# Two heads of a pair in 64 partitions each: row-tiled scores in a one-core mixture-of-experts and attention kernel

## The chip, the cores and the metric

The kernel runs on one core of a Trainium2 chip. The core has a matrix engine (TensorE, PE; its weight loads are listed as PEld), a vector engine (VectorE, DVE), a scalar engine (ScalarE, ACT), GpSimd (POOL) and SyncE (SP), which here only issues DMAs. The engines run their own instruction streams and meet at semaphores. The metric is the time of one execution on the device, in microseconds (us); lower is better.

## The reference

Four batches of 512 tokens of width 128 pass a Mamba block, a mixture of 8 experts (top 2), a gated FFN, the attention below, and the same FFN again, each with a normalised input and a residual. The change touches the attention and the work around its start.

```python
nh, hs, n_kvl = 16, 8, 64
k_eff = (W_dq.T @ W_uq.T @ W_uk).reshape(nh, hs, n_kvl)
v_eff = jnp.transpose((W_uv.T @ W_o.T).reshape(n_kvl, nh, hs), (1, 0, 2))
c_kv = x @ W_dkv.T
q = (x @ W_dq.T @ W_uq.T).reshape(B, T, nh, hs)
q_lat = jnp.einsum('bqhd,hdl->bhql', q, k_eff)
attn = jnp.einsum('bhql,bkl->bhqk', q_lat, c_kv) / sqrt(hs)
attn = jax.nn.softmax(jnp.where(causal, attn, -jnp.inf), axis=-1)
y = einsum('bhql,hld->bqhd', einsum('bhqk,bkl->bhql', attn, c_kv), v_eff)
```

The kernel folds the weights, so that each head has queries and keys of 8 numbers.

## The kernel before

**Stages.** The Mamba scan runs to about 313 us of the span. A loop over 46 expert blocks (`items`, with FFN tiles between some of them) runs to about 515 us. The attention with the first FFN's remainder follows to about 745 us, then the last FFN. One list of events, `in_moe`, says what each engine does besides block i: combine(b) adds gathered expert outputs to batch b, f_norm, f_normalise and f_turn prepare the FFN input, f_down and f_add finish the FFN, norm, normalise, turn, qk, qk_rest and vals prepare the attention of batch b. Each engine walks the same lists and takes the events that it has a part in, in that order, so what is late on one engine holds what stands behind it.

**Queries and keys.** A number of a query or key is split in three bf16 parts, and 7 products of parts give the score at near f32 precision: a head's rows are 7 x 8 = 56 (`QR`), and three more (`MR` = 59) take the row maximum's three parts against rows of ones. Heads are handled in pairs, r = 0 in partitions 0 to 63 and r = 1 in 64 to 127. `qq` holds the queries of both heads one above the other. `kz` holds the keys twice: in its slot for r the other head's 64 partitions are zero, so that a matmul over 128 partitions gives one head's scores. `clear_keys(b)` (POOL, L791) zeroes such a buffer and `place_zeros` (SP, L645) fills the spare query rows. There are three slots (`SL`) for four batches.

**Placing.** qk(b, w) (w = 0 queries, 1 keys) is one f32 matmul; ScalarE copies the first bf16 part (L979), VectorE forms the rest (L1373), POOL splits it (L815, L817). SyncE places the rows with 14 DMAs for each w (L656, `place`: 6 of part 0 after qk, 8 of parts 1 and 2 after qk_rest), 64 KB each.

**Attention.** `steps` runs over pairs a = 0 to 31 (batch b = a // 8, pair j = a % 8). For each pair, `maxima(b, j, n)` computes scores with queries as rows into PSUM banks 4 and 5 in turn, and VectorE reduces them to row maxima (L1383). It does so in 5 turns, of which the third holds both heads' 256 columns. Turn m needs turn m - 2 reduced. Six pairs later, `scores(c, q)` (two units c a pair, q = 0, 1) computes the scores of two heads with keys as rows, 128 to 512 columns by kt = c % 4, with a mask matmul of 128 columns for each head, into banks 0 to 3; ScalarE takes the exponential of both heads in one instruction (L1002); `values(c)` multiplies them by the values in four 32-column matmuls (f32), and after 4 units ScalarE copies the sums out (L1010). After half a batch, `split_max` (POOL, L826 to L829) splits the maxima, `place_max` turns them on TensorE (L1712), ScalarE copies them (L991) and issues two DMAs (L994) into the rows of `qq`; the first scores of that half wait for these.

**GpSimd besides.** It issues the indirect DMAs that store block outputs (L756), raises the variances to -1/2 for every normalisation (L735), which VectorE waits for before normalise and f_normalise, and adds attention outputs (L808).

**The start.** `ramp` puts the remaining combine, f_norm and FFN tiles into pairs 1 to 5; batch 1's norm, normalise, turn, qk and vals come out of `later` in pairs 0 to 3. SyncE fetches the expert outputs of batches 2 and 3 (`load_outputs`, L627) after the loop.

## Time and profile before

| | |
|---|---|
| Three runs | 789.94, 3284.54 and 3438.52 us (median 3284.54) |
| The profiled execution | 785.14 us |
| Its span, first to last instruction | 783.2 us, mean TensorE clock 0.932 |
| Expert loop, last part, 435 to 513 us | PE busy 77.50 of 78.00 us |
| Start of the attention, 513 to 571 us | PE 38.77, DVE 41.01 of 58.00 us |
| Pairs 8 to 31, 580 to 718.6 us | PE 124.02, DVE 99.31, ACT 77.37 of 138.60 us |
| Scores alone, 718.6 to 745 us | PE 22.69, ACT 19.84 of 26.40 us |

Busy time is the union of an engine's instructions; a matmul's record is longer than its pitch, since they overlap, so a busy TensorE isn't one at its peak. DMA issues of ScalarE (ACTq) aren't in its busy time. The chain names, from the last instruction back, what each step waited for.

### The profile page before, as it was taken

Reading aid. Unit: us, or ns where it says so; the run is one execution under the profiler, and the core shown is the slowest. Engines: PE = TensorE matmul, PEld = TensorE weight load, DVE = VectorE, ACT = ScalarE, POOL = GpSimd, SP = SyncE. Lnnn points to the kernel's source line nnn. Section 1 sums busy time; section 2 is a strip of 40 time slices with the busy share of each in tenths; the row PEclk is TensorE's granted clock in tenths of the full one; section 3 lists DMA queues with packets and bytes.
Section 4 is the critical chain, followed back from the end, with each engine's and each line's share of the span. In section 5 each row is a group of like instructions: output and inputs, shape, how many; then the busy total and the mean of one; then the engine's idle time right before and its main releaser. Section 6 shows DMA issues by size and latency. Waiting matters only on the chain.

```text
span 783.2 us, 10528 instructions
## 1 busy us (share of the span) xinstructions
PE 631.3 (81%) x3207; PEld 333.5 (43%) x3207; DVE 526.2 (67%) x1346; ACT 364.9 (47%) x621; POOL 317.0 (40%) x288
## 2 busy tenths in 40 slices
PE   1957787786377778798899999955899698998897
PEld 1412333352122233375566666732455344444455
DVE  6789999966999999434223634367677486786042
ACT  1546666434265666063444434311356364566721
POOL 5239878500599886124656312454002012101010
PEclk9978999998599999899999999975999799999999
DMA  6900000003000000300131101541504204200001
GB/s 153 343 0 2 0 0 1 0 0 108 3 17 20 15 0 0 79 11 35 42 106 42 63 15 27 82 93 28 68 12 62 43 3 61 38 3 1 2 15 40
DMA packets 31672, 32.04 MB, mean 41 GB/s; under 512 B 5394, under 2 KB 26914, under 8 KB 31362
## 3 DMA queue, kind: packets, MB, share of 16 engines
q1 hardware_dynamic: 26274, 25.45, 14.7%
q0 software_dynamic: 2496, 5.15, 1.9%
q10 hardware_dynamic: 2848, 0.78, 0.5%
q8 instruction: 27, 0.44, 0.2%
q14 instruction: 27, 0.22, 0.1%
HBM read 13.90 MB, written 9.25 MB: 30 GB/s over the span
## 4 chain that ended last, share of the span: by engine, by line
PE 40%; DVE 6%; ACT 4%; issue 4%; DMA 2%; another core or an unknown queue 2%; ACTq 1%; POOL 0%; DVEq 0%; POOLq 0%
PE ps L1462 35%; DVE arena L1383 3%; PE ps L1653 2%; DMA arena<-arena 2%; ACT arena L1002 2%; PE ps L1749 1%; ACTq L994 1%; DVE stats L1077 1%; DVE x L1323 1%; PE ps L1638 1%; PE ps L1756 0%; DVE nb L1090 0%; ACT arena L991 0%; ACT arena L1010 0%
## 5 line engine op out<-in xcount | busy, mean ns | idle before, releaser
L1462 PE MATMUL ps<-arena 128*128 (+12 forms) x1894 | 384.1, 394 | 74.3 <-DVE arena L1383 16.3
L1462 PEld LDWEIGHTS ps<-arena 128*128 128x128 f32 (+4 forms) x1894 | 166.9, 139 | 224.2 <-issue 106.5
L1462 PE MATMUL ps<-arena,ident 128*128 128x512 f32 x256 | 128.2, 634 | 44.9 <-DVE arena L1259 44.9
L1249 DVE TENSOR_TENSOR_SCAN arena<-ps,arena 128x512 f32<-128x512 f32 x128 | 148.4, 1207 | 5.3 <-ACT ps L942 3.1
L1383 DVE CUSTOM_DVE_ANT_0 arena<-ps,cmask 128x128 f32<-128x128 f32 (+3 forms) x256 | 115.0, 514 | 35.2 <-PE ps L1462 33.3
L771 POOL TENSOR_TENSOR arena<-arena 128x1024 f32<-128x1024 f32 x64 | 127.0, 1999 | 12.4 <-DVE arena L1249 4.5
L942 ACT ACTIVATE ps<-arena 128x512 f32<-128x512 f32 x128 | 88.4, 693 | 68.8 <-DVE arena L1249 68.8
L1002 ACT ACTIVATE arena<-ps 128x1024 f32<-128x1024 f32 (+3 forms) x128 | 85.1, 709 | 63.1 <-PE ps L1462 52.8
L1462 PEld LDWEIGHTS ps<-arena,ident 128*128 128x128 f32 x256 | 48.0, 199 | 105.7 <-DVE arena L1259 65.1
L756 POOL DMA_INDIRECT moe_out<-arena,xT x46 | 45.2, 982 | 97.1 <-DVE arena L1407 94.0
L1435 DVE TENSOR_TENSOR arena<-arena,ps 128x512 f32<-128x512 f32 x46 | 31.7, 689 | 69.0 <-PE ps L1462 44.0
L735 POOL TENSOR_TENSOR small<-small,neghalf 128x4 f32<-128x4 f32 (+1 forms) x18 | 22.2, 1235 | 109.5 <-DVE small L1339 65.2
L1259 DVE TENSOR_TENSOR arena<-arena,ps 128x1024 f32<-128x1024 f32 x49 | 58.7, 1199 | 0.2
L1048 ACT ACTIVATE arena<-ps 128x512 f32<-128x512 f32 x52 | 31.2, 599 | 53.8 <-PE ps L1462 48.7
L1041 ACT COPY arena<-ps 128x512 f32<-128x512 f32 x46 | 27.0, 588 | 35.9 <-PE ps L1653 32.2
L1415 DVE TENSOR_TENSOR arena<-arena,ps 128x512 f32<-128x512 f32 x18 | 12.4, 687 | 44.7 <-ACT arena L1022 28.1
L808 POOL TENSOR_TENSOR x<-x,arena 128x128 f32<-128x128 f32 x16 | 7.3, 457 | 85.4 <-DVE arena L1396 85.3
L933 ACT COPY arena<-ps 128x512 f32<-128x512 f32 x64 | 37.2, 583 | 8.4 <-PE ps L1462 8.1
L1407 DVE COPY arena<-ps 128x128 f32<-128x128 f32 x46 | 13.4, 290 | 39.0 <-PE ps L1462 22.8
L781 POOL TENSOR_TENSOR arena<-arena 128x1024 f32<-128x1024 f32 x15 | 30.0, 1997 | 16.2 <-DVE arena L1249 16.0
L748 POOL DMA_INDIRECT moe_rows<-nb,xT x32 | 31.7, 989 | 11.1 <-issue 6.9
L1462 PE MATMUL ps<-kmask,identb 128*128 128x128 bf16 x256 | 35.9, 223 | 0.0
(183 smaller groups left out, 667.7 us busy)
## 6 DMA issues: line engine op xcount, KB each, us to landing
arena<-arena SPq DMA_DIRECT2D x120, 64.0 KB
moe_rows<-arena SPq DMA_DIRECT2D x2, 1495.0 KB, 14.4
arena<-moe_rows SPq DMA_DIRECT2D x8, 325.0 KB, 5.0
arena<-in_L_attn_a_Wu SPq DMA_DIRECT2D x1, 2048.0 KB, 8.7
arena<-in_L_attn_a_Wg SPq DMA_DIRECT2D x1, 2048.0 KB, 8.3
arena<-moe_out SPq DMA_DIRECT2D x4, 512.0 KB, 4.7
x<-n_L_attn_a_hidden_states SPq DMA_DIRECT2D x4, 256.0 KB, 5.1
out<-x SPq DMA_DIRECT2D x4, 256.0 KB, 2.3
```

The lines of the kernel that those rows point to most:

```text
L748: G.indirect_dma_start(moe_rows[h], bass.IndirectOffsetOnAxis(ap=slotu[:, h, k, t:t + 1], axis=0), nbr[:, t // TB, t % TB, :], None).then_ ...
L756: G.indirect_dma_start(moe_out[h], bass.IndirectOffsetOnAxis(ap=target[:, h, k:k + 1], axis=0), yb[:, i % YR, :], None).then_inc(s_yst[i % ...
L771: G.tensor_tensor(dBx[:, g % RING, :, :], dx[:, :, cs], bs[:, g % BS, :].unsqueeze(1).to_broadcast([P, CT, L]), ALU.mult).then_inc(s_dbx, 1)
L933: S.copy(bs[:, g % BS, :], bank(4 + g % 2)).then_inc(s_bs, 1)
L942: S.activation(bank(6 + e), delta[:, e, c * L:c * L + L], ACT.Exp, scale=aneg[:, e, n:n + 1]).then_inc(s_da, 1)
L1002: S.activation(pt[:, c % 2, 2 * q:2 * q + 2, kt * P:L], ps[:, 2 * q:2 * q + 2, kt * P:L], ACT.Exp).then_inc(s_ex, 1)
L1048: S.activation(sg[:, m % 2, :], bank(m % 2), ACT.Silu, scale=1.0 if what[0] == "block" else DQ).then_inc(s_sg, 1)
L1249: V.tensor_tensor_scan(hst[:, g % STATES, e, :], bank(6 + e), dBx[:, g % RING, e, :], 0.0, ALU.mult, ALU.add).then_inc(s_scan, 1)
L1259: V.tensor_tensor(hC[:, k % SUMS, :, :], hst[:, g % STATES, :, :], bank(2 + g % 2).unsqueeze(1).to_broadcast([P, CT, L]), ALU.mult).then_i ...
L1383: last = V.tensor_tensor_reduce(out=junk[:, m % 2, col:col + w], in0=ps[:, 4 + m % 2, col:col + w], in1=cmask[:, L - w:L], scale=-1.0, sca ...
L1435: V.tensor_tensor(hs[:, i % 2, :], sg[:, m % 2, :], bank(2 + m % 2), ALU.mult).then_inc(s_hm, 1)
L1462: return T.matmul(o, l, rr, start=start, stop=stop)
```

## The change

Queries and keys of both heads lie in 64 partitions each, in one buffer per batch; matmuls of a head read 56 or 59 partitions of its half instead of all 128, and nothing has to be zero. The mask matmul, 128 columns over 128 partitions, becomes two over 64 partitions (64 and 128 columns) with `eyes`, two halves of an identity. Maxima have 6 turns, one head each. The buffers of batch 1 are free during the expert loop, so its norm, normalise, turn, qk(1, 0) and qk_rest(1, 0) move into blocks 37 to 45; f_down(1) and f_add(1) move from blocks 43 and 44 to 36 and 37, combine and the FFN tiles a block or more ahead. qk(1, 1) and vals(1) stay in pairs 0 and 1. Batch 3's preparation starts at pair 11 instead of 14 (it comes out of `later` with others). The keys of batches 1 to 3 are placed by DMAs that GpSimd issues, not SyncE. POOL's three clears of keys go, and its clear of the values of batch 3 moves into block 39.

```diff
-        turns = (((0, 0, 0), (0, 2, P)), ((1, 0, 0), (1, 2, P)), ((0, 1, 0), (1, 1, 2 * P)), ((0, 3, 0),), ((1, 3, 0),))
+        turns = (((0, 0, 0), (0, 2, P)), ((1, 0, 0), (1, 2, P)), ((0, 1, 0),), ((1, 1, 0),), ((0, 3, 0),), ((1, 3, 0),))
...
-                   (0, "use", "maxima", 1, "maxima", "values", "short"))
+                   (0, "use", "maxima", 1, "maxima", "values", "maxima", "short"))
-        ramp = {(1, 1): [("combine", 2), ("f_norm", 0, 2)], ...
+        ramp = {(0, 0): [("qk", 1, 1)], (0, 1): [("qk_rest", 1, 1)], (1, 0): [("vals", 1)], (1, 1): [("combine", 2), ("f_norm", 0, 2)], ...
-            for n in range(1, NB):
-                if a == max(0, PAIRS * n - 10):
+            for n in range(2, NB):
+                if a == (6, 11)[n - 2]:
...
-                  27: [("combine", 0), ("f_norm", 0, 0)], 28: [("f_normalise", 0, 0)], 29: [("f_turn", 0, 0)],
-                  30: [("combine", 1), ("f_norm", 0, 1)], 31: [("f_normalise", 0, 1)], 33: [("f_turn", 0, 1)],
-                  34: [("f_down", 0)], 35: [("f_add", 0), ("norm", 0)], 36: [("normalise", 0)], 37: [("turn", 0)],
+                  26: [("combine", 0), ("f_norm", 0, 0)], 27: [("f_normalise", 0, 0)],
+                  28: [("f_turn", 0, 0), ("combine", 1), ("f_norm", 0, 1)], 29: [("f_normalise", 0, 1)], 30: [("f_turn", 0, 1)],
+                  32: [("f_down", 0)], 33: [("f_add", 0), ("norm", 0)], 34: [("normalise", 0)], 35: [("turn", 0)],
+                  36: [("f_down", 1)], 37: [("f_add", 1), ("norm", 1)], 38: [("qk", 0, 0), ("normalise", 1)],
...
-                  43: [("f_down", 1)], 44: [("f_add", 1)]}
+                  43: [("turn", 1)], 44: [("qk", 1, 0)], 45: [("qk_rest", 1, 0)]}
...
+            def place_keys(b, parts):
+                for n, part in enumerate(K_PARTS):
+                    if part in parts:
+                        for r in range(2):
+                            rows = slice(64 * r + HS * n, 64 * r + HS * n + HS)
+                            pool.dma_start(kz[b][rows, :, :], qp[64 * r:64 * r + 64, 1, part, :]).then_inc(s_qk[b][1], 16)
+            def first_keys(b, w):
+                if w and b:
+                    pool.wait_ge(s_qh, 2 * b + 2)
+                    place_keys(b, (0,))
...
                 G.tensor_tensor(qp[:, w, 2, :], qr[:, w, :], qp[:, w, 1, :], ALU.subtract).then_inc(s_qp, 1)
+                if w and b:
+                    pool.wait_ge(s_qp, 2 * n + 2)
+                    place_keys(b, (1, 2))
...
-                    last = mm(ps[:, 4 + m % 2, col:col + w], qq[:, b % SL, j, qt * P:qt * P + P],
-                              kz[:, kslot(b), r, j, 0:w])
+                    rows = slice(64 * r, 64 * r + QR)
+                    last = mm(ps[:, 4 + m % 2, col:col + w], qq[b][rows, j, qt * P:qt * P + P], kz[b][rows, j, 0:w])
...
+                half = P // 2
                 for r in range(2):
-                    mm(ps[:, 2 * q + r, kt * P:L], kz[:, kslot(b), r, 2 * u + q, kt * P:kt * P + P],
-                       qq[:, b % SL, 2 * u + q, kt * P:L], stop=False)
+                    rows = slice(64 * r, 64 * r + MR)
+                    mm(ps[:, 2 * q + r, kt * P:L], kz[b][rows, 2 * u + q, kt * P:kt * P + P],
+                       qq[b][rows, 2 * u + q, kt * P:L], stop=False)
                 for r in range(2):
-                    last = mm(ps[:, 2 * q + r, kt * P:kt * P + P], identb[:], kmask[:], start=False)
+                    rows = slice(64 * r, 64 * r + 64)
+                    mm(ps[:, 2 * q + r, kt * P:kt * P + half], eyes[rows, 1:3, :].rearrange("p a c -> p (a c)"),
+                       kmask[rows, 1, :], start=False, stop=False)
+                for r in range(2):
+                    rows = slice(64 * r, 64 * r + 64)
+                    last = mm(ps[:, 2 * q + r, kt * P:kt * P + P], eyes[rows, 0:2, :].rearrange("p a c -> p (a c)"),
+                              kmask[rows, :, :].rearrange("p a c -> p (a c)"), start=False)
                 last.then_inc(s_s2, 1)
```

TensorE, half of a steady pair (maxima and scores of a unit with 512 columns), before: the names `arena` are `kz` and `qq`, and the 32x128 rows are values.

```order
L1462 MATMUL ps<-arena 128x128
L1462 MATMUL ps<-arena 128x384
L1462 MATMUL ps<-arena 128x512 x2
L1462 MATMUL ps<-kmask,identb 128x128 x2
L1462 MATMUL ps<-arena 128x128
L1462 MATMUL ps<-arena 128x384
L1462 MATMUL ps<-arena 128x512 x2
L1462 MATMUL ps<-kmask,identb 128x128 x2
L1462 MATMUL ps<-arena 128x256 x2
L1462 MATMUL ps<-arena 32x128 x4
```

After, in a pair of the same shape:

```order
L1464 MATMUL ps<-arena 128x128
L1464 MATMUL ps<-arena 128x384
L1464 MATMUL ps<-arena 128x512 x2
L1464 MATMUL ps<-kmask,arena 128x64 x2
L1464 MATMUL ps<-kmask,arena 128x128 x2
L1464 MATMUL ps<-arena 128x128
L1464 MATMUL ps<-arena 128x384
L1464 MATMUL ps<-arena 128x512 x2
L1464 MATMUL ps<-kmask,arena 128x64 x2
L1464 MATMUL ps<-kmask,arena 128x128 x2
L1464 MATMUL ps<-arena 128x256
L1464 MATMUL ps<-arena 32x128 x4
```

Each pair of mask matmuls has become two pairs, and the turn with both heads (128x256 x2) is split; the other 256 columns are a turn of their own further down.

GpSimd, from the split of batch 3's queries (L815, L817) over split_max (L826 to L829) and the split of the keys to the next normalisation's power (L735), before:

```order
L815 CAST arena<-arena 128x512 [waits q_rows_placed2,rest_ready]
L817 TENSOR_TENSOR arena<-arena 128x512 [waits parts_ready]
L826 CAST arena<-arena 128x8x4 [waits max_transposed,row_max_ready]
L827 TENSOR_TENSOR arena<-arena 128x8x4 [waits pool_chain]
L828 CAST arena<-arena 128x8x4 [waits pool_chain]
L829 TENSOR_TENSOR arena<-arena 128x8x4 [waits pool_chain]
L815 CAST arena<-arena 128x512 [waits k_rows_placed2,rest_ready]
L817 TENSOR_TENSOR arena<-arena 128x512 [waits parts_ready]
L735 TENSOR_TENSOR small<-small,neghalf 128x4 [waits variance_ready]
L808 TENSOR_TENSOR x<-x,arena 128x128 [waits attn_divided] x3
```

After (L819 and L821 are the split, L807 the placing of keys, L725 the power, now of f_norm(1, 0)):

```order
L819 CAST arena<-arena 128x512 [waits q_rows_placed2,rest_ready]
L821 TENSOR_TENSOR arena<-arena 128x512 [waits parts_ready]
L807 DMA arena<-arena 8x8x512 [waits first_part_ready]
L807 DMA arena<-arena 8x8x512 x5
L819 CAST arena<-arena 128x512 [waits k_rows_placed2,rest_ready]
L821 TENSOR_TENSOR arena<-arena 128x512 [waits parts_ready]
L807 DMA arena<-arena 8x8x512 [waits parts_ready]
L807 DMA arena<-arena 8x8x512 x7
L725 TENSOR_TENSOR small<-small,neghalf 128x4 [waits variance_ready]
```

The two lists are of the same stretch of work: fourteen DMA issues (6 of the first part, 8 of the others) now stand around the split of the keys and ahead of the power; fourteen for batch 1 stand ahead of f_norm(0, 2)'s power for batch 1, and fourteen for batch 2 ahead of norm(3)'s power and split_max(1, 0). The split_max that stood between the splits follows the power now.

SyncE at the end of the expert loop, before (L656 places queries or keys, L627 fetches the expert outputs of batches 2 and 3, L637 places ones, L645 zeros):

```order
L656 DMA arena<-arena 8x8x512 [waits first_part_ready]
L656 DMA arena<-arena 8x8x512 x5
L656 DMA arena<-arena 8x8x512 [waits parts_ready]
L656 DMA arena<-arena 8x8x512 x7
L627 DMA arena<-moe_out 128x4x256 [waits block_output_stored2,block_output_stored3,block_output_stored1,block_output_stored0] x2
L637 DMA arena<-arena 3x8x512 [waits key_rows_cleared,one_and_zero_rows_ready]
L637 DMA arena<-arena 3x8x512
L645 DMA arena<-arena 8x8x512 x2
L656 DMA arena<-arena 8x8x512 [waits first_part_ready]
```

After (L642 places, L624 fetches, L633 places ones):

```order
L642 DMA arena<-arena 8x8x512 [waits first_part_ready]
L642 DMA arena<-arena 8x8x512 x5
L642 DMA arena<-arena 8x8x512 [waits parts_ready]
L642 DMA arena<-arena 8x8x512 x7
L642 DMA arena<-arena 8x8x512 [waits first_part_ready]
L642 DMA arena<-arena 8x8x512 x5
L642 DMA arena<-arena 8x8x512 [waits parts_ready]
L642 DMA arena<-arena 8x8x512 x7
L624 DMA arena<-moe_out 128x4x256 [waits block_output_stored2,block_output_stored3,block_output_stored1,block_output_stored0] x2
L633 DMA arena<-arena 3x8x512 [waits one_rows_ready]
```

The placing of batch 1's queries has moved from behind the fetch to ahead of it, and the placing of zeros is gone.

## Rows read from the trace of the kernel before

**Rows 1.** Windows: busy us (count) of PE, PEld, DVE, ACT, POOL; clock, DMA share, GB/s.

```profile
435.00:513.00 78.00, 77.50 (x410) 52.20 (x408) 34.85 (x100) 33.28 (x65) 25.11 (x26) 1.00 0.22 39
513.00:571.00 58.00, 38.77 (x164) 21.00 (x165) 41.01 (x164) 8.96 (x14) 18.25 (x17) 0.76 0.37 62
...
580.00:718.60 138.60, 124.02 (x1066) 62.28 (x1065) 99.31 (x449) 77.37 (x124) 20.57 (x46) 0.95 0.21 30
718.60:745.00 26.40, 22.69 (x220) 11.13 (x219) 3.10 (x17) 19.84 (x31) 2.36 (x6) 1.00 0.00 2
```

**Rows 2.** Windows of VectorE's maxima alone (L1383): busy us (count), clock, DMA share, GB/s.

```profile
580.00:718.60 138.60, 85.36 (x384) 0.95 0.21 30
```

**Rows 3.** Timeline, ScalarE, around a place_max: start us, us, what, [idle <-releaser].

```profile
702.45 0.57 ACT L991 COPY arena<-ps 24x512 bf16<-24x512 bf16 x1 [0.22 <-PE ps L1712]
703.05 1.47 ACTq L994 DMA_DIRECT2D arena<-arena  x2
704.63 1.96 ACT L1002 ACTIVATE arena<-ps 128x512 f32<-128x512 f32 x4 [1.61 <-issue]
707.91 1.03 ACT L1002 ACTIVATE arena<-ps 128x1024 f32<-128x1024 f32 x1 [1.33 <-PE ps L1462]
```

**Rows 4.** Timeline, TensorE, masks and maxima of a pair.

```profile
698.78 0.28 PE L1462 MATMUL ps<-kmask,identb 128*128 128x128 bf16 x2
698.89 1.17 PE L1462 MATMUL ps<-arena 128*128 128x256 bf16 x12
```

**Rows 5.** Chain that ended last, around 606 us: start us, us, what.

```profile
606.67 8.39 DMA arena<-arena
```

**Rows 6.** The same chain around 656 us.

```profile
656.78 7.09 DMA arena<-arena
```

**Rows 7.** Windows after SyncE's last issue for batch 0, columns as in rows 1.

```profile
505.90:515.20 9.30, 8.07 (x51) 5.90 (x49) 3.15 (x7) 2.96 (x5) 2.90 (x3) 1.00 0.54 79
515.20:517.50 2.30, 1.24 (x7) 0.49 (x7) 1.77 (x11) 0.00 (x0) 2.27 (x2) 1.00 0.08 29
```

**Rows 8.** Timeline, SyncE's own DMA issues: first start, us to the end of the last, count.

```profile
485.49 20.35 SPq L656 DMA_DIRECT2D arena<-arena  x28
517.52 0.92 SPq L627 DMA_DIRECT2D arena<-moe_out  x2
```

**Rows 9.** DMA issues, 415 to 440 us: count, KB each, median us from issue to landing.

```profile
arena<-moe_out SPq DMA_DIRECT2D x2, 512.0 KB, 4.7
```

**Rows 10.** Timeline, GpSimd in the expert loop: an indirect DMA issued back to back.

```profile
366.40 0.96 POOL L748 DMA_INDIRECT moe_rows<-nb,xT  x1 [0.30 <-issue]
```

**Rows 11.** Groups by form, GpSimd from 505 to 783 us: busy us, mean ns of one.

```profile
L735 POOL TENSOR_TENSOR small<-small,neghalf 128x4 f32<-128x4 f32 x9 | 9.1, 1017 | 59.4 <-DVE small L1339 59.2
...
L817 POOL TENSOR_TENSOR arena<-arena 128x512 bf16<-128x512 f32 x6 | 6.9, 1156 | 0.5
...
L815 POOL CAST arena<-arena 128x512 bf16<-128x512 f32 x6 | 3.7, 610 | 19.3 <-DVE arena L1373 19.3
```

**Rows 12.** Timeline, VectorE at the start of the attention.

```profile
519.12 2.60 DVE L1339 TENSOR_SCALAR small<-mv 128x4 f32<-128x4 f32 x1
...
526.87 2.31 DVE L1323 SCALAR_TENSOR_TENSOR x<-arena,xT,x 128x128 f32<-128x128 f32 x8
...
549.66 1.11 DVE L1090 TENSOR_SCALAR nb<-x,mv,small 128x128 f32<-128x128 f32 x4
```

**Rows 13.** Timeline, VectorE in the expert loop, blocks 26 and 27.

```profile
432.71 0.69 DVE L1435 TENSOR_TENSOR arena<-arena,ps 128x512 f32<-128x512 f32 x1 [1.48 <-issue]
...
434.30 2.30 DVE L1323 SCALAR_TENSOR_TENSOR x<-arena,xT,x 128x128 f32<-128x128 f32 x8
...
438.07 0.69 DVE L1435 TENSOR_TENSOR arena<-arena,ps 128x512 f32<-128x512 f32 x1
```

**Rows 14.** Timeline, TensorE in the expert loop: qk(0, 0), f_down(1).

```profile
483.82 1.02 PE L1462 MATMUL ps<-arena,wqq 128*128 128x512 f32 x2
...
502.22 2.84 PE L1462 MATMUL ps<-wdT,arena 128*128 128x128 f32 x24
```

More of the change, by code:

```diff
@@ L233, in build, with head_rows @@
         rs = carve([TB, NH])
+        eyes = carve([3, P // 2], BF16)
+        assert at[0] <= moe_from - NB * L
+        NTOK = HB * L
+        at[0] = moe_from
+        xh = carve([2, P])
+        yb = carve([YR, D])
+        moe_bufs = at[0]
+        xg0 = carve([NBLK, NROW])
+        xg1 = carve([NBLK, NROW])
+        sg = carve([2, FF])
+        hs = carve([2, FF])
+        hT = carve([2, FT * P])
+        gt = carve([2, TB, 2, D])
+        xg = (xg0, xg1)
+        def head_rows():
+            return carve([NH // 2, L], BF16)
+        first_rows = head_rows(), head_rows()
+        VALUES_AT = HIDDEN_AT - 2 * L - NB * TB * NH * 32
+        assert at[0] <= VALUES_AT
+        at[0] = moe_bufs
+        q1, q2, k2, k3 = (head_rows() for _ in range(4))
         yn = carve([TB, D])
-        assert at[0] <= 11 * 1024 - SPARE
-        at[0] = 11 * 1024 - SPARE
-        kz = carve([SL, 2, NH // 2, L], BF16)
+        k1 = gt[:, :, :, :, :].rearrange("p b j k d -> p (b j k d)").bitcast(BF16).rearrange("p (j l) -> p j l", l=L)
+        q3 = h2T[:, :, :].rearrange("p b l -> p (b l)").bitcast(BF16).rearrange("p (j l) -> p j l", l=L)
+        qq, kz = (first_rows[0], q1, q2, q3), (first_rows[1], k1, k2, k3)
+        at[0] = VALUES_AT
         vv = carve([NB, TB, NH, 32])
         fsg = carve([2, L])
-        assert at[0] <= HIDDEN_AT
-        at[0] = HIDDEN_AT
+        assert at[0] == HIDDEN_AT
         fhh = carve([2, HT, L])
@@ L306, in build @@
         s_aexp = sem("exp_A_ready")
-        s_ones = [sem(f"ones_placed{b}") for b in range(SL)]
+        s_ones = [sem(f"ones_placed{b}") for b in range(NB)]
         s_vpad = sem("value_padding_ready")
-        s_rows = sem("one_and_zero_rows_ready")
-        s_kz = sem("key_rows_cleared")
+        s_rows = sem("one_rows_ready")
         s_rs = sem("reciprocal_sum_ready")
@@ L378, in build @@
         s_qk = [[sem(f"{w}_rows_placed{b}") for w in "qk"] for b in range(NB)]
-        s_qz = [sem(f"q_zeros_placed{b}") for b in range(NB)]
         s_vv = sem("v_ready")
@@ L673, in _ @@
             place_ones(0)
-            place_zeros(0)
             load_outputs(0)
@@ L681, in _ @@
             load_outputs(3)
+            for b in range(1, NB):
+                place_ones(b)
             attend(parts, steps)
@@ L817, in split_qk @@
                 G.tensor_tensor(qp[:, w, 2, :], qr[:, w, :], qp[:, w, 1, :], ALU.subtract).then_inc(s_qp, 1)
+                if w and b:
+                    pool.wait_ge(s_qp, 2 * n + 2)
+                    place_keys(b, (1, 2))
             def split_max(b, q):
```

97 lines of the change are left out of this document (31 added, 66 removed).

## The prediction

> **What bounds the kernel now.** Read the windows by stage first [rows 1]. In the last part of the expert loop TensorE is busy in 77.5 of 78 us: what is added to it there costs its full time. In pairs 8 to 31 (580 to 718.6 us, 24 pairs) TensorE is busy in 124.0 of 138.6 us, 5.17 a pair, VectorE in 99.3 (4.14 a pair, of which its maxima are 85.36 / 24 = 3.56 [rows 2]) and ScalarE in 77.4 (3.2 a pair). TensorE is the nearest to a bound, with about 1 us a pair above VectorE. The timeline of ScalarE around a place_max shows the second limit [rows 3]: copy 0.57, two DMA issues 1.47, then the exponentials, with 1.61 and 1.33 us idle at that place. Third, the chain that ended last holds two long DMAs, the maxima's of a half batch, of 8.39 and 7.09 us [rows 5, 6]: SyncE's 28 placings of a batch lie in the queues ahead of them, at 20.35 / 28 = 0.73 us each to issue [rows 8]. Such waits stand in pairs 14 and 22, where batches 2 and 3 are prepared. Without them a pair would take (138.6 - 12.8) / 24 = 5.24 us (the 12.8 is worked out below). When the exponentials are all that is left (718.6 to 745), ScalarE is busy in 19.8 of 26.4 us and TensorE in 22.7 [rows 1].
>
> The start of the attention (513 to 571) is bound by neither engine alone: TensorE 38.8 and VectorE 41.0 of 58 us at a granted clock of 0.76 [rows 1]. It follows two things: the landing of batch 0's keys (DMA share 0.54 until 515.2, then 0.08 [rows 7]) and the chain through combine(2) on VectorE at 526.87 to the normalisation of the FFN input at 549.66 [rows 12].
>
> **The change, part by part** (span; each time is an estimate from the rows named).
>
> *Start of the attention.* combine(0) goes a block up, ahead of a product that ran at 432.71; with its statistics it takes 438.07 - 434.30 = 3.8 us, and 1.48 us were idle ahead of that product [rows 13]. That is 0 to 2.3 late; I take 0.9, since half of the eight operations can fit the gap. f_down(1), 2.84 us of TensorE, now stands ahead of qk(0, w) [rows 14], so batch 0's rows are placed 2.84 + 0.9 = 3.7 later, and the first maxima start at 515.3 + 3.7 = 519. turn(1) and qk(1, 0) (1.02 and less [rows 14]) add to TensorE's loop, whose end moves to about 516, ahead of 519: hidden. The key and zero fills of GpSimd go; they had stretched an operation of VectorE on 128x4 numbers to 2.60 us [rows 12]. Against this stand 14 placings of batch 1's queries that SyncE now issues ahead of the fetch of the expert outputs of batches 2 and 3, which it issued at 517.52 [rows 8]. 14 x 0.73 = 10.2, and a fetch lands 4.7 after its issue [rows 9]: 532.4, or 533.5 with the loop's lateness. combine(2) started at 526.87, so it is 5.5 to 7 late. Batch 1's normalisation, turn and queries no longer stand in pairs 0 to 3 (3.3 us of VectorE, from the same operations of batch 0) and the two fills' stretches of about 2 us go, so f_normalise(0, 3) comes at about 550.3 instead of 549.66: +0.6. Pairs 6 and 7 gain 1.0 by the cadence below. Together **-0.4**; bounds -5 (the fetch not delayed) and +5 (nothing given back).
>
> *Late maxima.* GpSimd takes 14 of the 28 placings of a batch, and the rest has gone before the maxima's DMA. A prompt landing costs no more than the idle 1.33 us of rows 3, so 8.39 + 7.09 - 2 x 1.33 = **-12.8** [rows 3, 5, 6]. The keys' bytes are the same, but spread in time by GpSimd's issues. Bounds -15.5 and -6 (one of the two stays late).
>
> *Cadence.* Two masks of 128 columns have a pitch of 0.11 [rows 4] (0.055 each) at the high clock. A score of 512 columns is then 4 x 0.055 = 0.22, the mean one (320 columns) 0.14. If the two heads of a (c, q) run in different halves of the array side by side, one score of the two is hidden, 0.14, and the masks take 0.08 for 64 + 128 columns instead of 0.11: 0.17 for each of 4 (c, q) of a pair, 0.7. Maxima of two heads stand in different turns and gain nothing; the sixth turn costs a semaphore more. Not all arrives: the floors of VectorE (4.14) and of ScalarE with its issues (3.2 + 1.47 / 2 = 4.0 [rows 1, 3]) lie near 5.24 - 0.7 = 4.54. I take 0.5 a pair, 24 x 0.5 = **-12**; bounds 0 (neither concurrency nor shorter waits) and -17 (all 0.7).
>
> *GpSimd's queue.* Let d be the time that GpSimd is held by one placing. No such DMA is in the trace. SyncE's is 0.73 [rows 8]; an indirect DMA back to back is 0.96 + 0.30 = 1.26 [rows 10]; it computes its addresses from a table, which a plain one doesn't, so I take 0.8, nearer to the first. A batch's 14 stand around a split (0.61 + 1.16 [rows 11]) and ahead of a power (1.02 [rows 11]). Pairs are 4.7 us long now. Batch 2: from qk(2, 1), end of pair 9, to place_max(1, 0), end of pair 12, are 3 pairs, 14.2 us; GpSimd needs 14 d + 2.8 + split_max (four short operations, 2.5 with their waits): stall 14 d - 8.9, 2.3 us at 0.8. Batch 3: from qk(3, 1), end of pair 17, to f_normalise(1, 0), middle of pair 19, are 7.0 us; GpSimd needs 14 d + 2.8 + 1.4 (hand-overs with VectorE): stall 14 d - 2.8 = 8.4 us. VectorE then stands before f_normalise, its maxima behind it, TensorE after two turns. Batch 1: placings end at 522 + 14 d + 2.8 = 536, the power is wanted at about 539 behind combine(2): none. Together **+10.8** (2.4 + 8.4).
>
> *Scores alone.* ScalarE's 19.84 and one pair of issues, 21.3, are the floor of these 26.4 us [rows 1, 3]; TensorE's saving brings half of the 5.1: **-2.5**, bounds 0 and -5.
>
> The sum: -0.4 - 12.8 - 12 + 10.8 - 2.5 = -16.9. The profiled execution has a span of 783.2 us and took 785.14, 1.9 more: 783.2 - 16.9 + 1.9 = 768.2. The median of the three runs shown, 3284.54, is of another level, which nothing in the trace explains; the forecast is for the level of the profiled execution and of the run at 789.94.
>
> **Two rules beside it.** Rows 4 show one load and one matmul of 128 columns in 0.055 us, whatever the 128 rows hold. The Trainium skill ("TensorE: Matmul & The Clock Gate", LDWEIGHTS) says that a weight load's time follows its columns and not its contraction rows, so half as many partitions are not a shorter load; and it says that loads overlap running matmuls when their row groups differ. By the first alone the cadence term would be nearer to 0 and by the second near -17; the rival "loads bound" carries the first. The Trainium skill ("SBUF — State Buffer", on structural stalls) also says that a DMA which GpSimd describes, about 620 ns alone, takes about 3100 ns when a VectorE copy holds the shared port. By 0.62 the queue's term would be +6; by 3.1 it would be +100, but the row shows an indirect DMA at 0.96 with VectorE working between [rows 10], and VectorE's maxima read from PSUM. The rival "slow issues" has its mechanism.
>
> **The rivals.**
> *Cheap issues*: d at or below 0.5. place_max(1, 0) waits for nothing, and f_normalise(1, 0) for 14 d - 2.8 = 4.2 at most: 757 to 762; take 760. [...] Against: GpSimd's own 0.96.
> *Loads bound*: a (c, q) has six loads and matmuls instead of four, 6 x 0.055 = 0.33 as the floor of a 128-column unit, where before it was 0.22. Short units lose 0.11, long ones gain 0.14: the cadence gives -3 and not -12: 777.
> *No gain from TensorE*: the heads overlap, but VectorE's 4.14 and ScalarE's issues keep the pace, with gaps as now (5.24 against 4.14): 768.2 + 12 - 2 = 778.
> *Slow issues* (the other side): d at 1.26 or more, since GpSimd writes what SyncE's ring does not. At 1.26: 8.8 + 14.8 + 3.4 (now batch 1's power is late too) = 27.0 instead of 10.8: 784. It decides from d = 1.28 on: slower than before; slower by 2% (800.8) needs a total of 43.4, and 28 d - 11.7 + 14 d - 14.2 gives that at d = 1.65. The place is VectorE before f_normalise(1, 0) and TensorE before place_max(1, 0). For it: VectorE is busy 72% there and may hold GpSimd's issues up. Against: rows 10.
> *Starved start*: combine(2) 7 us late is not given back: 768.2 + 5 = 773.
>
> **How the numbers follow.** The forecast 0.40 (its own range 761 to 775), cheap issues 0.18 (752 to 763), loads bound or no gain 0.20 (774 to 782), slow issues 0.17 (782 and above, 0.12 of it above 801), starved start 0.05. The range, 753 to 788, leaves out 0.03 below and 0.15 above. A measurement of this kernel can tell about 2% from no change, 15.7 us: faster is below 769.4. That takes 0.50: cheap issues whole, 0.29 of the forecast's 0.40, 0.03 of the rest. Slower by 2%: 0.12. The remaining 0.38 is within 2%.
>
> **What would show it.** In the changed kernel's profile: no DMA over 3 us in the chain at the maxima of pairs 12 and 20; GpSimd's placings with a pitch of 0.8; an idle stretch of 8 us on VectorE ahead of f_normalise(1, 0) that is ended by GpSimd's power, and one of 2 us on TensorE ahead of place_max(1, 0); pairs of 4.7 us without them, scores of two heads that start within 0.05 us of each other; first maxima at 519; combine(2) at 533.5. It would be wrong if the pitch of the placings is over 1.2, if pairs keep 5.2, or if the rows of batch 0 land much later than 519.

## Result and profile after

The changed kernel isn't faster. Against the kernel before its time has the ratio 1.007, with a 95% interval of 1.004 to 1.010: some 5 us more where 17 less were forecast, and outside the range of 753 to 788. This ratio leaves out executions more than 1.5% above a kernel's fastest, which are 15 of the changed kernel's 28 (they spread from 788 to 806 us, one of 2050 aside); over all 28 the medians are 800.49 and 788.21 us, 12.3 apart. The execution that was profiled, 799.18 us, is the longest of those compared and lies close to that median. So the 14.2 us that its span has more than that of before (797.4 against 783.2) are more than the ratio says; the places are read from it, and the sizes are taken from runs with one thing changed.

| us of the span | before | after | difference |
|---|---|---|---|
| First maxima (VectorE) | 515.7 | 523.3 | +7.5 |
| Maxima of pairs 0 to 7, first to last | 64.2 | 73.9 | +9.7 |
| Maxima of pairs 8 to 31 | 138.6 | 135.5 | -3.1 |
| Last maximum to the end | 64.6 | 64.7 | +0.1 |

The windows of the changed kernel (columns as in rows 1) with the same stages, cut where its own maxima stand:

```profile
523.25:597.13 73.88, 46.58 (x235) 21.25 (x237) 44.95 (x192) 13.07 (x21) 13.69 (x23) 0.73 0.29 41
597.13:732.66 135.53, 113.96 (x1261) 53.62 (x1259) 99.41 (x451) 76.88 (x124) 36.41 (x74) 0.95 0.20 30
732.66:758.80 26.14, 20.79 (x267) 9.31 (x264) 3.01 (x17) 19.86 (x32) 2.35 (x6) 0.93 0.01 2
```

Against rows 1 TensorE is busy 114.0 us in pairs 8 to 31 instead of 124.0: the row tiles are there. But the span of these pairs falls by 3.1 us only, and the maxima's own busy time is as it was (85.54 against 85.36 [rows 2]). In pairs 0 to 7 TensorE's mean granted clock is 0.73, in the last window 0.93 where it was 1.00 before.

The chain that ended last at the start of the attention:

```profile
518.30 1.00 POOL moe_out L746
...
519.61 9.72 DMA moe_out<-arena,xT
...
529.39 11.88 DMA arena<-moe_out
...
541.29 1.15 DVE x L1325 x4
```

Neither TensorE nor VectorE is in it for 22 us. GpSimd issues the last store of a block's output at 519.61; it lands 9.72 us later. In the kernel before it was issued at 515.23, and the fetch behind it followed at 517.52 [rows 8], 2.3 us later. Only when the stores have landed may SyncE issue the fetch of batches 2 and 3, and that takes 11.88 us to land. combine(2) starts at 541.29, not at 526.87 [rows 12] and not at 533.5 as forecast. The timeline of SyncE shows what lies in the queues ahead of both (L642 places, L624 fetches):

```profile
490.42 33.36 SPq L642 DMA_DIRECT2D arena<-arena  x42
529.39 0.93 SPq L624 DMA_DIRECT2D arena<-moe_out  x2
530.36 4.55 SPq L633 DMA_DIRECT2D arena<-arena  x6
```

In two windows of this stretch (columns as in rows 1) the DMA share is 0.63 and then 1.07, so the DMA engines are busy all the time; TensorE, busy for 5.08 of the second window's 12.30 us, has a granted clock of 0.50 in it, its lower level:

```profile
521.00:523.00 2.00, 0.38 (x4) 0.17 (x4) 0.00 (x0) 0.00 (x0) 0.00 (x0) 0.64 0.63 89
529.00:541.30 12.30, 5.08 (x18) 2.35 (x16) 3.73 (x18) 0.58 (x1) 8.11 (x14) 0.50 1.07 142
```

GpSimd's placings, and VectorE before f_normalise(1, 0), both in their timelines (pair 19):

```profile
653.16 3.39 POOL L807 DMA_DIRECT2D arena<-arena  x6 [0.84 <-ACT arena L981]
...
658.71 0.58 POOL L807 DMA_DIRECT2D arena<-arena  x1 [0.30 <-POOL arena L821]
659.64 3.89 POOL L807 DMA_DIRECT2D arena<-arena  x7 [0.35 <-issue]
663.55 1.04 POOL L725 TENSOR_TENSOR small<-small,neghalf 128x4 f32<-128x4 f32 x1
```

```profile
658.04 0.08 DVE L1385 DVE_READ_ACCUMULATOR2_ANT arena<- 128x1 f32 x1
...
664.70 1.12 DVE L1092 TENSOR_SCALAR nb<-x,mv,small 128x128 f32<-128x128 f32 x4 [3.41 <-POOL small L725]
```

Six placings take 3.39 us and seven 3.89: 0.56 each, not 0.8. VectorE stands 3.41 us for GpSimd's power. Under VectorE's statistics at 658 to 659.5 one issue came 0.35 late; no more is seen of a port held by VectorE. The +100 us that the prediction worked out from the Trainium skill ("SBUF — State Buffer", on structural stalls) don't arise here.

The row tiles themselves, in TensorE's timeline of a steady pair: the two heads' scores start together (x2 in 0.34 us for 2 x 384 columns, where the kernel before starts them 0.17 apart), and the four masks take 0.25. One turn of maxima (56x512) stands ahead of the values, the sixth behind them:

```profile
713.99 0.34 PE L1464 MATMUL ps<-arena 59*128 59x384 bf16 x2 [0.21 <-ACT arena L1004]
714.16 0.25 PE L1464 MATMUL ps<-kmask,arena 64*128 64x64 bf16 x4
714.25 1.69 PE L1464 MATMUL ps<-arena 56*128 56x512 bf16 x10
```

ScalarE around the place_max has not changed (1.61 and 1.38 idle, as 1.61 and 1.33 in rows 3).

### The profile page after: what moved, and what is told of

The parts are those of the page before. It is cut to its first block, busy times and chain, and to the rows that moved or that the text cites. A ratio compares the mean times of both kernels' runs of the same rounds, so it can differ in the third digit from the quotient of the medians.

```text
span 797.4 us, 11068 instructions
## 1 busy us (share of the span) xinstructions
PE 621.9 (78%) x3463; PEld 321.0 (40%) x3463; DVE 525.2 (66%) x1346; ACT 363.9 (46%) x621; POOL 330.8 (41%) x331
## 4 chain that ended last, share of the span: by engine, by line
PE 34%; issue 6%; DVE 6%; ACT 5%; DMA 3%; POOL 3%; another core or an unknown queue 2%; ACTq 1%; DVEq 0%; POOLq 0%; SPq 0%
PE ps L1464 29%; ACT arena L1004 3%; DVE arena L1385 2%; PE ps L1655 2%; DMA arena<-moe_out 1%; DMA moe_out<-arena,xT 1%; PE ps L1757 1%; ACTq L996 1%; POOL arena L807 1%; POOL moe_out L746 1%; DVE nb L1092 1%; PE ps L1764 1%; DVE x L1325 1%; PE ps L1640 1%
## 5 line engine op out<-in xcount | busy, mean ns | idle before, releaser
L1464 PE MATMUL ps<-arena 128*128 (+15 forms) x1894 | 366.3, 399 | 94.9 <-DVE arena L1385 36.9
L1464 PEld LDWEIGHTS ps<-arena 128*128 128x128 f32 (+5 forms) x1894 | 156.7, 137 | 262.2 <-issue 112.8
L1385 DVE CUSTOM_DVE_ANT_0 arena<-ps,cmask 128x128 f32<-128x128 f32 (+3 forms) x256 | 112.7, 488 | 34.3 <-PE ps L1464 33.6
L725 POOL TENSOR_TENSOR small<-small,neghalf 128x4 f32<-128x4 f32 (+1 forms) x18 | 22.3, 1240 | 106.2 <-DVE small L1341 61.9
L1464 PE MATMUL ps<-kmask,arena 64*128 64x64 bf16 (+1 forms) x512 | 41.8, 207 | 0.0
## 6 DMA issues: line engine op xcount, KB each, us to landing
arena<-moe_out SPq DMA_DIRECT2D x4, 512.0 KB, 11.9
```

Source lines behind the costliest of these rows:

```text
L1385: last = V.tensor_tensor_reduce(out=junk[:, m % 2, col:col + w], in0=ps[:, 4 + m % 2, col:col + w], in1=cmask[:, L - w:L], scale=-1.0, sca ...
L1464: return T.matmul(o, l, rr, start=start, stop=stop)
```

## The experiments

**Where the start goes.** First SyncE's order alone.

```diff
             for i in range(2 * NBLK):
-                attend(parts, in_moe.get(i, []))
+                attend(parts, [e for e in in_moe.get(i, []) if e[1:] != (1, 0)])
             load_outputs(2)
             load_outputs(3)
+            place_first(1, 0)
+            place_rest(1, 0)
```

> The changed kernel, but SyncE issues the 14 placings of batch 1's queries after the fetch of the expert outputs of batches 2 and 3, not ahead of it. Theory A (these placings hold up the last stores of block outputs and the fetch behind them in the DMA queues): the fetch is issued at about 521 instead of 529.4 and lands by 527, combine(2) starts at about 531 instead of 541.3, and the time falls by 8 to 12 us against the changed kernel, to within 3 us of the kernel before or below it. Theory B (the start is late because the loop itself ends later, by f_down(1), turn(1) and qk(1, 0) ahead of batch 0's rows): the fetch may move, but the first pairs don't, and the time falls by less than 3 us.

Measured: ratio 1.0141 [1.0095, 1.0186], median 796.15 us. The profiled execution began its first maxima 2.6 us later than the changed kernel's, and its expert loop stands 2 us later at the first store and 3 at the last, which the edit can't have caused. The last store and the fetch, in the kernel before, the changed one and this run:

```profile
515.23 0.97 POOL L756 DMA_INDIRECT moe_out<-arena,xT  x1 [0.76 <-DVE arena L1407]
...
519.61 0.97 POOL L746 DMA_INDIRECT moe_out<-arena,xT  x1 [0.30 <-issue]
...
522.75 0.97 POOL L748 DMA_INDIRECT moe_out<-arena,xT  x1 [0.30 <-issue]
525.83 0.93 SPq L624 DMA_DIRECT2D arena<-moe_out  x2
```

From the last store's issue to the fetch's it is 3.1 us here, 9.8 in the changed kernel and 2.3 before; the fetch itself lands after 5.2 us (median of the two) and not 11.9 or more. Within the start, pairs 0 to 7 took 68.6 us instead of 73.9, -5.3, and pair 2, which holds combine(2), 9.9 instead of 16.7. So the fetch was late because of the placings, as theory A has it. The time of an execution doesn't show the gain: its ratio is above the changed kernel's 1.007, its median 4.3 us below that of all the changed kernel's executions. The mechanism is shown by the trace alone.

> As the run before, and GpSimd splits batch 1's queries after the last two stores of block outputs, not between them (1.9 us of work). If the last stores gate the fetch, the fetch and combine(2) come another 1 to 2 us earlier and the time falls by as much; if the fetch is no longer what the first pairs wait for, nothing moves (under 1 us).

```diff
-                attend(parts, in_moe.get(i, []))
+                attend(parts, [e for e in in_moe.get(i, []) if e != ("qk_rest", 1, 0)])
             put_block(2 * NBLK - 2)
             put_block(2 * NBLK - 1)
+            split_qk(1, 0)
```

Measured: ratio 1.0076 [1.0028, 1.0123], median 795.75. The last store's issue is at 518.44 (519.61 in the changed kernel), the fetch at 522.21 (529.39), combine(2) at 533.73 (541.29), and the maxima of pair 7 end 7.3 us earlier. The split's own place gives combine(2) nothing: counted from the store of block 30, which neither edit touches, the last store comes 0.8 us earlier than in the run before, and combine(2) 74.4 us after it in both; in both it follows VectorE's own maxima and no longer the fetch. The chain now shows what is next:

```profile
511.79 9.80 DMA arena<-arena
...
521.83 0.64 PE ps L1467 x4
522.47 0.77 DVE arena L1388 x4
```

The first maxima wait for batch 0's last placing, which was 9.8 us in the queues. That 533.73 is near the 533.5 of the forecast is chance: it was reached only after the order was changed, and behind another wait.

**What row tiles and turns are worth.** The kernel before, with one thing of the change each.

```diff
-        turns = (..., ((0, 1, 0), (1, 1, 2 * P)), ...)
+        turns = (..., ((0, 1, 0),), ((1, 1, 0),), ...)
-                   (0, "use", "maxima", 1, "maxima", "values", "short"))
+                   (0, "use", "maxima", 1, "maxima", "values", "maxima", "short"))
```

> The kernel before with the sixth turn alone (the 256 columns of the second head in a turn of their own, matmuls over 128 partitions as before). If the sixth turn costs a hand-over of 0.2 to 0.4 us a pair, the time rises by 5 to 9 us and the difference to the run before is what row tiles give; if it costs nothing, the time is within 2 us of the kernel before.

Measured: ratio 1.0199 [1.0154, 1.0244]. The sixth turn alone makes the kernel before some 2% slower. Windows of its pairs 0 to 7 and 8 to 31:

```profile
518.76:587.76 69.00, 45.54 (x222) 24.26 (x225) 50.40 (x207) 14.51 (x23) 17.82 (x17) 0.80 0.30 49
587.76:734.10 146.34, 127.14 (x1052) 64.46 (x1068) 100.38 (x452) 76.80 (x124) 20.64 (x46) 0.93 0.21 28
```

Pairs 8 to 31 take 146.3 us and not 138.6, +7.7 or 0.32 a pair; pairs 0 to 7 take 69.0 and not 64.2, +4.8. TensorE and VectorE have the same work as before: what is new is one more hand-over from TensorE to VectorE and back. Not all of the 0.32 need be the hand-over's own: pairs 14 and 22, with their late maxima, hold 3.6 of the 7.7 us, and in pairs 24 to 31, where the granted clock is 1.00 in both kernels, the difference is 1.5 us, 0.19 a pair.

> The kernel before, with nothing of its order or placing changed; only maxima and scores read 56 or 59 partitions of their head's half (so that the two heads of a unit can run side by side), in six turns, since two row tiles may not write one bank at a time. The masks stay two matmuls over 128 partitions. Theory C (row tiles shorten the pairs by 0.5 us, the changed kernel loses this elsewhere): pairs 8 to 31 shorten by 8 to 12 us and the time is 776 to 780. Theory D (VectorE, ScalarE and the hand-overs set the pace, TensorE's saving falls into its own waits): pairs 8 to 31 shorten by less than 4 us and the time is within 4 us of the kernel before.

```diff
+                    rows = slice(64 * r, 64 * r + MR)
-                    mm(ps[:, 2 * q + r, kt * P:L], kz[:, kslot(b), r, 2 * u + q, kt * P:kt * P + P],
-                       qq[:, b % SL, 2 * u + q, kt * P:L], stop=False)
+                    mm(ps[:, 2 * q + r, kt * P:L], kz[rows, kslot(b), r, 2 * u + q, kt * P:kt * P + P],
+                       qq[rows, b % SL, 2 * u + q, kt * P:L], stop=False)
```

Measured: ratio 1.0499 [1.0438, 1.056], far from both theories. Three windows of its pairs:

```profile
650.00:690.00 40.00, 34.91 (x268) 13.10 (x267) 26.75 (x123) 21.48 (x35) 6.42 (x10) 0.91 0.30 40
698.00:730.00 32.00, 32.00 (x168) 9.43 (x167) 16.38 (x73) 12.42 (x19) 2.85 (x7) 0.50 0.01 2
730.00:740.00 10.00, 8.69 (x77) 3.29 (x73) 7.43 (x34) 5.26 (x9) 0.92 (x4) 0.96 0.00 0
```

From 683 to 730 us the granted clock is 0.50, the lower of the two levels (1.2 GHz), most of it while TensorE is busy without a break; as it fell, TensorE stood for 3.61 us, until 684.85, for the late maxima of pair 22. Pairs 23 to 26 take 7.8 to 9.4 us there. Against the run with six turns alone pairs 8 to 31 take 22.8 us more in the two traces, and 20.3 of them are in the pairs with a low clock (22 to 27, 30 and 31); the mean granted clock is lower in each of its four executions (0.884 to 0.902 against 0.922 to 0.926). At the high clock its pairs are no shorter than that run's (pair 28: 5.01 against 5.07; pair 29: 5.33 against 5.19; pairs 8 to 21 together 86.9 against 84.4). So most of the loss of 25 us goes with the clock, and the row tiles gain nothing in it although they are there. The masks' run below shows a reason.

**Five turns.** The kernel never lets two row tiles write one bank at a time (no run here tries it), hence six turns. But the 256 columns of one head of two neighbouring pairs can share one:

```diff
+        TURNS = 5
+        def head_turn(j, n):
+            if n == 2:
+                return tuple((j % 2, 1, 2 * P * k, j - j % 2 + k) for k in range(2))
+            return tuple((n % 2 if n < 2 else n - 3,) + rest + (j,) for rest in (((0, 0), (2, P)) if n < 2 else ((3, 0),)))
```

> The changed kernel with five turns a pair: the 256-column maxima of one head of two neighbouring pairs share a turn (pair j even: head 0 of j and j + 1; odd: head 1 of j - 1 and j), so no two row tiles write one bank at a time. Theory C (row tiles save TensorE time that reaches the pairs, and the sixth turn takes it back; by the run with six turns alone it costs 0.32 us a pair in pairs 8 to 31 and 4.8 us in pairs 1 to 7): the maxima end 10 to 13 us earlier and the time is 787 to 790 where the changed kernel has 799. Theory D (what row tiles save is lost at each passage between tiles of 64 and of 128 rows, and turns don't matter here): under 3 us.

Measured: ratio 0.9930 [0.9885, 0.9975], median 784.15: as theory C has it, and 0.7% below the kernel before. Windows of pairs 0 to 7 and 8 to 31:

```profile
523.96:591.44 67.48, 43.38 (x237) 20.32 (x238) 44.77 (x193) 13.42 (x21) 13.73 (x23) 0.73 0.31 45
591.44:719.49 128.05, 105.77 (x1258) 51.30 (x1257) 97.62 (x452) 76.57 (x124) 36.56 (x74) 0.96 0.20 32
```

128.05 us and not 135.5 (-7.5, the same as the +7.7 of the sixth turn in the kernel before), and 67.5 and not 73.9 (-6.4). Pairs 24 to 31, at a granted clock of 1.00 in both, take 38.5 and not 41.0.

> The run before it, with batch 1's queries placed after the fetch and split after the last stores. If the fetch's delay and the sixth turn add up, another 5 to 8 us come off: 780 to 784, below the kernel before. If the fetch no longer sets the start once the turns are fewer, less than 3 us.

Both edits together: ratio 0.9817 [0.9751, 0.9883], median 778.38. Pairs 0 to 7 take 61.5 us, another -6.0, and the median is 5.8 below that of five turns alone. The two add up.

**GpSimd's placings.** The other half of the change's placing is undone.

```diff
             def place_rest(b, w):
-                if w and b:
-                    return
...
-                if w and b:
-                    pool.wait_ge(s_qp, 2 * n + 2)
-                    place_keys(b, (1, 2))
```

> The changed kernel with all 28 placings of a batch issued by SyncE again; GpSimd issues none. The 3.41 us that VectorE stood before f_normalise(1, 0) in pair 19 should go, and the DMAs of the maxima should be late again where they stand behind 28 placings. With batch 3 prepared at pairs 17 and 18 and its maxima placed in pair 20, two pairs later: if the lateness comes back it costs 4 to 9 us in pairs 12 and 20 (time 800 to 805); if the earlier start of batch 3 alone had cured it, the time falls by about 3 to 5 us (794 to 796).

Measured: ratio 1.0111 [1.0072, 1.0150], median 797.58. Pair 19 takes 6.4 us instead of 9.4: the stand is gone. In its place the chain has these two again:

```profile
624.85 5.82 DMA arena<-arena
...
674.68 4.71 DMA arena<-arena
```

Pairs 14 and 22 take 9.8 and 9.4 us (6.6 and 7.5 in the changed kernel, 13.9 and 10.4 before). So GpSimd's placings cost 3.0 us in pair 19 and save 3.2 + 1.9 in the two others. In the time this doesn't show: the interval overlaps that of the changed kernel. My expectation named the wrong pairs (12 and 20, where place_max stands): the wait comes two pairs later, with the scores that need the rows.

> The second run of this call with the keys placed by SyncE as in the third. Its difference to the second run should be that of the third to the changed kernel: -5 to +6 us, so 775 to 790.

Measured: ratio 0.9889 [0.9848, 0.9929], median 781.85: on the side of GpSimd's placings again, though the intervals of the two overlap. With five turns both sides are larger: pairs 19 and 20 take 9.4 us instead of 14.9, so GpSimd's queue costs 5.6 there, and pairs 14, 15, 22 and 23 take 35.7 instead of 25.6, so the late maxima would cost 10.1.

> The run with five turns and the fetch first, and one empty place between f_norm(1, 0) and f_normalise(1, 0), so that VectorE wants the power half a pair (2.4 us) later. If the stand of 3.4 us before f_normalise is GpSimd's queue of placings, pair 19 (9.89 us) shortens by 2 to 2.5 and so does the time; if it waits on something that moves along, nothing.

```diff
-  later += [("f_norm", 1, o), ("f_normalise", 1, o), ("f_turn", 1, o)]
+  later += [("f_norm", 1, o)] + [None] * (o == 0) + [("f_normalise", 1, o), ("f_turn", 1, o)]
```

Measured: ratio 0.9908 [0.9870, 0.9945], median 779.75. VectorE's wait for the power falls from 4.05 to 2.38 us; pairs 19 and 20 together take 13.0 instead of 14.9. The mechanism is seen in the trace; the time doesn't show it, the interval lies above that of the run it was made from and overlaps it.

> The run before it, and the two DMAs of a half batch's maxima (8 half batches) are issued by SyncE, not by ScalarE, which then goes from its copy to the next exponentials. If ScalarE's 1.47 us of issuing paces the pairs with a place_max, up to 0.5 to 1.5 us come off each of 8: 4 to 10 us in all. If TensorE's order or VectorE paces them, under 2 us.

```diff
+            def send_max(b, q):
+                sp.wait_ge(s_mr, 2 * b + q + 1)
+                for r in range(2):
+                    sp.dma_start(qq[b][...], mrow[...]).then_inc(s_mp[b][q], 16)
```

Measured: ratio 0.9837 [0.9791, 0.9883], median 775.21. In pair 28 ScalarE starts its next exponentials 0.02 us after the copy, where it had issued for 1.48; pairs 24 to 31 take 40.9 us and not 41.6. That is under 1 us for two place_max, the low end of what was expected. What takes up the rest of the time freed wasn't looked into.

**The masks.** In the run with five turns and the fetch first, the masks are again two matmuls over 128 partitions.

```diff
-                for r in range(2):
-                    rows = slice(64 * r, 64 * r + 64)
-                    mm(... eyes[rows, 1:3, :] ..., kmask[rows, 1, :], start=False, stop=False)
...
+                for r in range(2):
+                    last = mm(ps[:, 2 * q + r, kt * P:kt * P + P], identb[:], kmask[:], start=False)
```

> The run with five turns and the fetch first, and the masks as before the change: two matmuls of 128 columns over 128 partitions for each (c, q) instead of four over 64. Theory E (a passage between tiles of 64 and of 128 rows holds the next weight load until the last matmul has almost ended, about 0.1 us and an exposed load of 0.1 each): two passages more for each of 4 (c, q) make a pair 0.5 to 1 us longer than the 4.6 to 5.5 of that run, pairs 8 to 31 take 140 to 155 us instead of 131.9 and the time rises by 10 to 25. Theory F (what made the kernel before slow with row tiles was something else, its late DMAs or its clock): one mask pair less shortens a pair, and the time is the same or up to 3 us less.

Measured: ratio 1.0195 [1.0111, 1.0280]. Its four executions take 793.53 to 807.11 us, those of the run with masks as row tiles 770.58 to 780.19. In the two traces (spans of 791.8 and 778.4) pairs 8 to 31 take 140.1 us and not 131.9, although the mean granted clock in them is 0.95 and not 0.91. Pairs 24 to 31 of the kernel before, of the run with five turns and of this one, at a clock of 1.00 in all three (columns as in rows 1):

```profile
676.50:718.60 42.10, 38.55 (x355) 19.51 (x353) 33.57 (x155) 25.03 (x40) 4.70 (x13) 1.00 0.01 3
...
681.00:719.50 38.50, 32.41 (x414) 15.68 (x412) 31.79 (x152) 24.47 (x39) 4.73 (x13) 1.00 0.01 3
...
684.50:726.70 42.20, 39.46 (x350) 15.03 (x349) 32.59 (x149) 24.92 (x39) 4.68 (x13) 1.00 0.01 3
```

With the old masks the row tiles of the scores give nothing (42.2 against 42.1); with the masks tiled too they give 3.6 us, 0.45 a pair. TensorE's timeline in a pair:

```profile
701.00 0.28 PE L1468 MATMUL ps<-kmask,identb 128*128 128x128 bf16 x2
701.21 0.50 PE L1468 MATMUL ps<-arena 56*128 56x128 bf16 x4
701.64 0.28 PE L1468 MATMUL ps<-kmask,identb 128*128 128x128 bf16 x2
701.86 1.33 PE L1468 MATMUL ps<-arena 56*128 56x256 bf16 x12
```

Between 701.21 and 701.86 four matmuls of the heads and two masks take 0.65 us. The masks start at 701.64, when the 0.50 of the four is all but over (701.71), and the next four start at 701.86, when the masks' 0.28 is (701.92): each passage between tiles of 64 and of 128 rows starts 0.07 us before the end of what runs, where the second mask starts 0.16 before the end of the first. The weight loads aren't drawn ahead either: the mask's starts together with it at 701.64, where that of the last 256-column matmul of the heads starts 0.16 before it. In the run with masks as row tiles the same work (pair 28) takes 3.62 us a pair, here 4.28. The Trainium skill ("TensorEngine Tiling (Array Packing)", Key Properties) says that a change of tiling mode drains the engine; the trace agrees: from two scores of 384 columns to what follows their masks it is 0.49 us here and 0.26 in the other run, 0.22 for a pair of passages, and over the four pairs of passages of pair 28 it is 0.17 on the mean. This explains why row tiles gained nothing in the kernel before with its old masks, and it is what the change's four small mask matmuls are for.

**Batch 0's rows first.**

```diff
-                  36: [("f_down", 1)], 37: [("f_add", 1), ("norm", 1)], 38: [("qk", 0, 0), ("normalise", 1)],
-                  39: [("qk_rest", 0, 0)], 40: [("qk", 0, 1)], 41: [("qk_rest", 0, 1)], 42: [("vals", 0)],
+                  36: [("qk", 0, 0)], 37: [("qk_rest", 0, 0)], 38: [("qk", 0, 1)], 39: [("qk_rest", 0, 1)],
+                  40: [("vals", 0), ("f_down", 1)], 41: [("f_add", 1), ("norm", 1)], 42: [("normalise", 1)],
```

> The run with the gap and with SyncE's maxima, and in the expert loop batch 0's queries and keys come two blocks earlier (blocks 36 to 39), ahead of f_down(1), f_add(1), norm(1) and normalise(1), which go to blocks 40 to 42. If the landing of batch 0's rows at 521 to 526, some 3 to 5 us after the loop's last matmul, is what the first maxima wait for, they start at 517 to 519, about when the loop ends, and the time falls by 3 to 6 us (770 to 772 against a kernel before at 786 to 788). If the fetch of outputs 2 and 3, which doesn't move, sets the start anyway, pair 2 takes longer by as much and the time is the same.

Measured: ratio 0.9853 [0.9804, 0.9903], median 776.98, the same as the run it was made from. The first maxima no longer follow a DMA but TensorE's own work, and start at 521.0, in an execution of span 774.7. Nothing that the time can tell came of it. In the trace, counted from the store of block 30, the first maxima come 1.8 us earlier than in the run it was made from (61.4 against 63.2), and the maxima of pair 7 end 3.5 earlier; then pairs 8 to 31 take 130.5 us instead of 127.6 at a mean granted clock of 0.92 instead of 0.93, and most of the gain is gone. Why they do stays open.

The versions with five turns and the fetch first (0.9817, 0.9837 and 0.9853) can't be told from each other; each takes 1.5 to 2% less than the kernel before.

## Why the prediction was wrong

Two terms failed, each by some 17 us: the cadence of the pairs and the start.

**The cadence, the first step that failed.** The forecast was -12 in pairs 8 to 31, "the sixth turn costs a semaphore more". Row tiles do overlap, one score hidden and the masks at 0.25 for four. With five turns pairs 24 to 31 take 38.5 us, 0.45 a pair less than the 42.1 of before, close to the 0.5 taken; but the twelve pairs from 8 to 23 that hold no long wait gain nothing (+0.7 in all), so the row tiles give -2.9, not -12. And the sixth turn adds 0.31 to 0.32 a pair: 7.5 us in pairs 8 to 31, and another 4.8 to 6.4 in pairs 0 to 7. For pairs 8 to 31 alone the term is +4.6 and not -12. Why the pairs with other work beside them gain nothing wasn't tried apart; the change also moved that work (batch 3's preparation starts at pair 11, not 14), so these twelve pairs don't hold the same things as before, and -2.9 is what is left over, not a measurement of row tiles alone. TensorE's saving was priced, the hand-over to VectorE through two banks wasn't. How it costs its time is argued and not shown: with "turn m needs turn m - 2" and the values (about 1 us) ahead of the last turn, VectorE stands whenever a turn comes late. The saving itself hangs on the masks: with them over 128 partitions it is gone. The prediction priced the smaller masks as 0.03 us less work and not as passages saved.

**The start, the second.** Forecast -0.4, measured +17.2 in the profiled execution. The delay of the fetch was named, and put at 5.5 to 7 us after 526.87; it was 14.4. What was missed is that the fetch waits for the last stores, and that the last of these takes 9.72 us to land while the placings are under way, instead of 2.3; and that the fetch then takes 11.88 us and not the 4.7 of rows 9. Placing the queries behind the fetch gives back 5 to 7 us. The other part is the sixth turn's 6.4 in pairs 0 to 7, which the term left out. The first maxima start 4.2 us later than the 519 forecast. The executions' own shift explains 0.9 of it: the loop's first store stands at 339.6 us instead of 338.7. From that store to the first maxima it is 177.0 us before and 183.7 in the changed kernel (181.2 to 185.3 in the runs made from it), so +6.6 where 3.7 were reckoned. SyncE's placings begin 4.0 later by this count, near the 3.7, but the 28 of batch 0 take longer to issue: 22.31 us in the two runs where they stand alone, instead of 20.35.

**Late maxima.** Right, and nearly in size: with five turns pairs 14 and 22 take 7.2 and 5.7 us instead of 13.9 and 10.4, -11.3 against -12.8.

**GpSimd's queue.** The mechanism was right, and its size off: d is 0.56 and not 0.8. By the forecast's own formula 14 d - 2.8 is 5.0 in pair 19, measured 3.4, and nothing stands before place_max(1, 0), where 14 d - 8.9 is below zero. (The 2.5 us in it for split_max were too much: its four operations take 1.1.) The term was +10.8 and is 3.6 by pairs 19 and 20; giving the placings back to SyncE takes 3.2 from them with six turns and 5.6 with five. Of the rivals "cheap issues" had this part nearly right (d at or below 0.5); its time, 760, was not near.

**Scores alone.** Forecast -2.5, measured +0.1 to the end of the span. But the granted clock fell here in the profiled execution (0.93 where it was 1.00), and still the last exponentials end 22.8 us after the last maximum instead of 23.5. With the same scores at 1.00, in the run with the queries after the fetch, it is 22.0: so -1.5, inside the bounds.

**Rivals.** By the time "slow issues" (784 and above) was nearest, but its reason is wrong: d is 0.56 and not 1.26. "Loads bound" and "no gain from TensorE" (777, 778) come next, for reasons that aren't the ones found. "Starved start" named the right place at 5 us and a chance of 0.05.

The sum by measured sizes, for the profiled execution: first maxima +7.5 and pairs 0 to 7 +9.7 (the sixth turn +6.4, the fetch +6.0, and -2.7 left over, for batch 1's work gone from there and the row tiles, not told apart); pairs 8 to 31 -11.3 for the late maxima, +3.6 for GpSimd in pairs 19 and 20, -2.9 left over for the row tiles, +7.5 for the sixth turn, so -3.1; behind them nothing. That is +14.2 where -16.9 was forecast.

## What to carry to other kernels

Price a split of a work item by its hand-overs as well as by its engine time: here one more turn through two banks cost 7.5 us in pairs 8 to 31, where tiling the matmuls left 2.9. When DMAs move earlier in a shared queue, follow every transfer that comes behind them and what in turn waits for that one, stores included. Use row tiles for all matmuls of a stretch, or for none: here two full mask matmuls for each pair of scores took the whole gain back (42.2 against 42.1 us in eight pairs).
